# Four layers on one core: fill and drain of the pipeline rearranged, places of all side operations fitted anew

**Trace summary.** One profiled execution on the slowest core, in us unless ns is written; L12 is line 12 of the kernel. 1 busy time (PEld: TensorE's weight loads), 2 busy tenths in 40 slices (PEclk: granted clock), 3 DMA queues, 4 the chain that ended last, 5 costly groups with the idle time before them and its releaser, 6 DMA issues.

```text
span 5454.5 us, 54997 instructions
## 1 busy us (share of the span) xinstructions
PE 4531.0 (83%) x16792; PEld 2409.9 (44%) x16792; DVE 4640.3 (85%) x4711; ACT 3256.7 (60%) x5572; POOL 4057.9 (74%) x2838
## 2 busy tenths in 40 slices
PE   4678888888888898888888888888889888888765
PEld 1243444444444444444444444444444444444423
DVE  2729899998999999999999999899999999999373
ACT  2336566666666666666666666666666666666252
POOL 1818787887878888787788788787878878787172
PEclk8668899999999999998999999999999999998776
DMA  4616666676766666676666667676666667666161
GB/s 144 221 44 233 224 237 223 232 240 215 240 214 240 229 232 229 226 252 220 229 224 236 230 232 239 217 244 214 239 229 234 229 225 250 218 229 219 45 206 58
DMA packets 355068, 1164.54 MB, mean 214 GB/s; under 512 B 39355, under 2 KB 79348, under 8 KB 354774
## 3 DMA queue, kind: packets, MB, share of 16 engines
q1 hardware_dynamic: 310614, 1106.42, 59.9%
q10 hardware_dynamic: 44160, 54.60, 3.1%
HBM read 1140.78 MB, written 20.10 MB: 213 GB/s over the span
## 4 chain that ended last, share of the span: by engine, by line
PE 43%; DVE 19%; POOL 11%; issue 10%; ACT 9%; DMA 5%; SPq 1%; DVEq 0%; POOLq 0%; ACTq 0%
DVE hw L1039 8%; PE ps L926 7%; PE ps L698 6%; POOL hw L1057 6%; PE ps L1231 5%; PE ps L1277 5%; PE ps L1304 4%; DVE ps L1025 3%; PE ps L1222 3%; POOL hw L1064 3%; DMA cs<-bc_scratch 2%; PE ps L1139 2%; PE ps L1320 2%; ACT da L975 2%; DVE mx L1397 2%
## 5 line engine op out<-in xcount | busy, mean ns | idle before, releaser
L1057 POOL TENSOR_TENSOR hw<-hw,cs 128x1024 f32<-128x1024 f32 x1024 | 2413.1, 2357 | 668.9 <-DVE hw L1039 604.2
L1039 DVE TENSOR_TENSOR_SCAN hw<-da,ps 128x1024 f32<-128x1024 f32 x1024 | 2333.4, 2279 | 66.1 <-ACT da L975 23.5
L975 ACT ACTIVATE da<-dt,a_neg 128x510 f32<-128x510 f32 x2048 | 1332.0, 711 | 175.2 <-DVE hw L1039 171.9
L1064 POOL TENSOR_TENSOR hw<-hw 128x512 f32<-128x512 f32 x1024 | 1298.1, 1268 | 66.3
L926 PE MATMUL ps<-hw,ident 128*128 128x512 f32 x2048 | 1177.7, 680 | 172.7 <-POOL hw L1064 172.7
L1025 DVE TENSOR_TENSOR ps<-ps,bs 128x1024 f32<-128x1024 f32 x1024 | 1255.9, 1226 | 38.8 <-ACT ps L989 11.3
L926 PEld LDWEIGHTS ps<-hw,ident 128*128 128x128 f32 x2048 | 398.6, 212 | 621.8 <-issue 322.6
L698 PE MATMUL ps<-hT,w_in 128*128 128x512 f32 x1024 | 532.7, 657 | 67.8 <-DVE dt L886 47.8
L1372 ACT ACTIVATE pts<-ps 128x512 f32<-128x512 f32 x512 | 278.5, 593 | 428.5 <-PE ps L1304 428.5
L1397 DVE TENSOR_REDUCE mx<-ps 128x2 f32<-128x512 f32 x512 | 330.9, 680 | 164.2 <-PE ps L1277 163.7
L1277 PE MATMUL ps<-k,q 32*128 32x256 f32 x2048 | 347.1, 464 | 106.1 <-DVE mx L1397 106.1
(11 more groups left out here) (178 smaller groups left out, 5296.6 us busy)
## 6 DMA issues: line engine op xcount, KB each, us to landing
bs<-bc_scratch SPq DMA_DIRECT2D x1024, 512.0 KB, 4.3
cs<-bc_scratch SPq DMA_DIRECT2D x1024, 512.0 KB, 4.9
taps<-taps_scratch SPq DMA_DIRECT2D x32, 512.0 KB, 5.6
xhat<-in_x ACTq DMA_DIRECT2D x16, 512.0 KB, 7.7
gate<-gates_scratch ACTq DMA_DIRECT2D x64, 128.0 KB, 5.1
x_b<-in_x ACTq DMA_DIRECT2D x16, 512.0 KB, 6.6
x_scratch<-x_b ACTq DMA_DIRECT2D x16, 512.0 KB, 2.9
x_c<-x_scratch ACTq DMA_DIRECT2D x16, 512.0 KB, 6.5
```

The source lines that it names most:

```text
L975: ins = nc.scalar.activation(da[q % (AHEAD + 1)][:, k, :, 1:S], dt_[:, c, :].rearrange("p (b s) -> p b s", b=GB)[:, :, 1:S], ACT.Exp, scal ...
L1039: nc.vector.tensor_tensor_scan(tile[:, :, :].rearrange("p n t -> p (n t)"), da[s % (AHEAD + 1)][:, :, :, :].rearrange("p n b s -> p (n b s)"),
L1057: nc.gpsimd.tensor_tensor(tile[:, :, :], tile[:, :, :], cs[s % C_RING][:, :, :], ALU.mult)\
L1064: nc.gpsimd.tensor_tensor(tile[:, 0, :], tile[:, 0, :], tile[:, 1, :], ALU.add)\
```

**Starting point.**

- time, median of 3 runs: 5471.16 us (5450.6 to 5473.3)
- the profiled execution: 5456.22 us, span 5454.5 us
- DVE busy: 4640.3 us (85%)
- PE busy: 4531.0 us (83%), mean granted clock 0.89
- POOL busy: 4057.9 us (74%)
- ACT busy: 3256.7 us (60%)
- scan on DVE: product with B, recurrence: 1255.9 + 2333.4 us, 1024 of each
- chain that ended last: PE 43%, DVE 19%, POOL 11%, issue 10%, ACT 9%

**Task.**

```python
# state-space layer (layers 0 and 2), per sequence
h = layernorm(x) * (1 + scale) + shift
xm, z = split(h @ W_in);  u = silu(conv4(xm))
dtr, Bm, Cm = split(u @ W_xp);  dt = softplus(dtr @ W_dt + b_dt)
for t:  hst = hst * exp(dt[t] * A) + (dt[t] * u[t]) * Bm[t];  y[t] = sum(hst * Cm[t])
x = x + gate * (((y + u * D) * silu(z)) @ W_out)
# attention (layer 1)
att = softmax(q @ k.T + mask);  y = att @ v
x = x + silu(layernorm(y) * (1 + scale) + shift) @ W_out + b_out
# linear attention (layer 3)
y = softmax(q) @ (softmax_over_tokens(k).T @ v);  x = x + ... (the same tail)
```

**Change tried.** The order of the segments is now a list, `PLAN`, with tables of places of its own for the segments at both ends; the tables of the steady segments have new numbers throughout. In the fill, scan 0 of group 1 follows scan 0 of group 0 directly, and its segment holds back0, attn_a, attn_b and front1 of group 0. In the drain, scan 1 of group 14 has back0, attn_a, attn_b and front1 of group 15 beside it, and scan 1 of group 15 follows. Between two scans of the same layer `flush` issues the last steps of the first. The waits on what came before in a shared buffer are rewritten for the new order. The copy ahead of the moments of each norm is left out. The rows of the biases and the mask were 2 partitions high and are now 128 high, all but two of them zero. `keep_result` moved from front1 to mid1.

```diff
+def even(i):
+    return step((0, i), [("attn_b", i - 1), ("front1", i - 1)],
+                [("rest0", i), ("back1", i - 2), ("lin_a", i - 2), ("mid1", i - 1)], "even")
+def odd(i):
+    return step((1, i - 1), [("back0", i), ("attn_a", i), ("front0", i + 1)],
+                [("rest1", i - 1), ("lin_b", i - 2), ("mid0", i + 1)], "odd")
+PLAN = [odd(-1),
+        step((0, 0), [("front0", 1)], [("rest0", 0)], "first"),
+        step((0, 1), [("back0", 0), ("attn_a", 0), ("attn_b", 0), ("front1", 0)],
+             [("mid0", 1), ("rest0", 1), ("mid1", 0)], "second"),
+        odd(1)]
+for _i in range(2, NG - 1):
+    PLAN += [even(_i), odd(_i)]
+PLAN += [even(NG - 1),
+         step((1, NG - 2), [("back0", NG - 1), ("attn_a", NG - 1), ("attn_b", NG - 1), ("front1", NG - 1)],
+              [("rest1", NG - 2), ("lin_b", NG - 3)], "last_but_one"),
+         step((1, NG - 1), [], [("back1", NG - 2), ("mid1", NG - 1), ("rest1", NG - 1), ("lin_a", NG - 2),
+                                ("lin_b", NG - 2)], "last"),
+         step(None, [], [("back1", NG - 1), ("lin_a", NG - 1), ("lin_b", NG - 1)], "end")]
...
+def prior(l, g):
+    if l == 0:
+        return (1, g - 2) if g >= 2 else (0, g - 1) if g else None
+    return (0, g + 1) if g + 1 < NG else (1, g - 1)
...
         def ln_moments(dve, ln, pc, n, tiles, tag=""):
             dve.wait_ge(pc.of("st" + tag), pc.upto(n, "st" + tag))
-            nc.vector.tensor_copy(ln.spare, one_col[:, 0:1])
...
-                             row.unsqueeze(1).broadcast_to([2, RB, D]), start=True, stop=False,
+                             row.unsqueeze(1).broadcast_to([P, RB, D]), start=True, stop=False,
...
-                                 mb[0:2, :].unsqueeze(1).broadcast_to([2, 2, S]), start=True, stop=False,
+                                 mb[:, :].unsqueeze(1).broadcast_to([P, 2, S]), start=True, stop=False,
...
+        def flush(eng, e, l, g):
+            if e == "pe":
+                for q in (STEPS - 2, STEPS - 1):
+                    reduce(eng, l, g, q)
+            elif e == "pool":
+                times_c(eng, l, g, STEPS - 1)
+                add_pair(eng, l, g, STEPS - 1)
+            elif e == "dve":
+                gated(eng, l, g, IC - 1)
...
+        def segment(eng, e, k):
+            scan_now, _, _ = PLAN[k]
+            scan_then = PLAN[k - 1][0] if k else None
+            follows = scan_now is not None and scan_then is not None and scan_now[0] != scan_then[0]
+            if scan_then is not None and not follows:
+                flush(eng, e, *scan_then)
...
+            streams = [scan] + [lane_pieces(eng, e, k, lane) for lane in range(2)]
```

Two of the tables, before and after (a place of -100 is ahead of the scan's first step):

```diff
-    "attn_a": { "pe": [6.8, 7.467, 7.633, ... 18.3, 19.8, 20.55, 20.8],
+    "odd":    "attn_a": { "pe": [6.8, 8.8, 9.05, ... 18.1, 18.767, 19.033],
+    "second": "attn_a": { "pe": [2, 3.7, 3.9, ... 18.767, 19.033, 21.8],
+              "attn_b": { "pe": [22.633, 22.967, 25.6, ... 29.073, 29.118, 29.164],
+              "mid0":   { "pe": [-100.857, -100.714, -100.571, -100.429, -100.286, -100.143],
```

**Outcome.** Change in run time: -1.4%.

| | before | after |
|---|---|---|
| median | 5460.88 us (4 runs, 5448.15 to 5473.3) | 5385.15 us (4 runs, 5373.13 to 5402.86) |
| ratio | | 0.9864, 95% interval 0.9834 to 0.9893 |
| span of the profiled execution | 5454.5 us | 5401.1 us |
| DVE busy, share of span | 4640.3 us, 85% | 4656.6 us, 86% |
| fill, to the first step of the fourth scan segment | 700.9 us | 658.9 us |

The last three lines are worked out from the starts of the recurrence in the two traces (a segment begins with its first one). The two ends, fill and drain, gave 42 and 32 us; the steady part gave nothing and grew by 20 us, although the copies are gone.

What follows compares the result with a forecast made beforehand. VectorE was taken to set the pace while a scan runs. From 5,471 us, 116 for both ends, 22 for copies and 30 for new places were subtracted, giving 5,303; predicted 5,300 us, range 5,215 to 5,390.

Steps and rivals of the forecast that it cites:

- the new order of the fill: First scan segments: side work of a segment without a scan moves under a scan; claimed 54 us gained.
- that of the drain: Last scan segments: side work of a segment without a scan moves under a scan; claimed 62 us gained.
- the copies left out: VectorE, ahead of the moments: 76 copies in 2,400 us at 142 ns, some 22 us saved over the kernel.
- the new places of the operations in the steady segments: Steady part: places fitted anew recover some idle time, longest named 55.7 us before the maxima; 30 us taken.
- the bias and mask matmuls with 128 instead of 2 rows: TensorE's bias and mask matmuls made 128 rows high; counted as nothing.
- The sum for the other side: Slower case, chance 0.04: new places suit worse, some 28 steady segments grow 8 us each, crowded ones take 270; about 5,580 us.
- both crowded segments: One segment at each end with both attention pieces and the following front under one scan; estimated 220 us each.
- The step: The prediction's reasoning for this change, with its estimates for both ends, copies, rows and places; faster given 0.92.

**Why the forecast was too large: one term of the wrong sign, one two to four times too big, one missed.**

The forecast was 5,300 us: 54 us from the new order of the fill, 62 from that of the drain, 22 from the copies left out, 30 from the new places of the operations in the steady segments, nothing from the bias and mask matmuls with 128 instead of 2 rows. The measured parts ("segments" is worked out from the starts of the recurrences in the traces, the rest are differences of median times):

| part | forecast | measured |
|---|---|---|
| fill | -54 us | -42 to -48 us (segments) |
| drain | -62 us | -15 us with the copies and the 2-row matmuls, -28 to -32 us with neither (segments); -49 to -58 us by the medians of the latter |
| copies | -22 us | about -14 us (5,404 against 5,391 us) |
| bias and mask matmuls with 128 rows | 0 | -46 us (5,391 against 5,344 us) |
| new places in the steady segments | -30 us | +41 to +50 us (5,344 against 5,385 and 5,394 us) |

**Main cause.** The places fitted anew for the steady segments were to win 30 us and cost 41 or more. With the old tables of these segments put back alone, the changed kernel takes 5,344 us, 121 us below the kernel before (5,465); with the new ones it takes 5,385 and, measured again, 5,394 us. That is 71 to 80 of the 95 us that are missing from the forecast gain of 171. The ends come next: with the new fill and drain alone the kernel takes 5,404 us, a gain of 61 where 116 were forecast. The rows, set to nothing, gave 46 us back. Without them the time would have been some 5,431 us (an estimate, 5,385 + 46), so that 5,385 us lies inside the stated range, 5,215 to 5,390, is luck. The sum for the other side does not come out either: its own terms (28 segments 8 us longer each, both crowded segments 270 instead of 220 us) give 5,471 + 224 - 16 - 22 = 5,657 us and not 5,580.

**The new places: wrong sign.** The step said that they would recover some of VectorE's idle time, up to 55.7 us before the maxima. I looked at named waits alone. Over the 27 steady segments VectorE's time can be split, from the starts and durations of all its instructions: with the old places 4,096 us of durations, less 217 us of overlap, plus 30 us of gaps under 0.1 us, plus 270 us of longer waits, 4,180 us in all; with the new ones 4,098 - 194 + 39 + 288 = 4,231 us. So 32 of the 51 us are lost between neighbours, and 18 us are waits. This is an account of two traces; no run changed one of the two alone. The timeline of VectorE in the changed kernel shows the first kind:

```profile
743.00 1.23 DVE L1220 TENSOR_TENSOR ps<-ps,bs 128x1024 f32<-128x1024 f32 x1
744.14 0.68 DVE L1203 TENSOR_TENSOR dtx<-ps,sz 128x512 f32<-128x512 f32 x1
744.74 2.27 DVE L1234 TENSOR_TENSOR_SCAN hw<-da,ps 128x1024 f32<-128x1024 f32 x1
747.05 1.23 DVE L1220 TENSOR_TENSOR ps<-ps,bs 128x1024 f32<-128x1024 f32 x1
748.31 2.29 DVE L1234 TENSOR_TENSOR_SCAN hw<-da,ps 128x1024 f32<-128x1024 f32 x1
```

The product (L1220) and the recurrence (L1234) wait for each other. Next to each other they stand 0.03 us apart: 747.05 + 1.23 = 748.28, and the recurrence starts at 748.31. With a side operation between them each starts some 0.08 us before its forerunner ends: 744.14 against 744.23, 744.74 against 744.82. An operation that depends on its neighbour thus pays about 0.117 us more (medians: 35 ns after the end against 82 ns before it). The tables' new places leave 67 of the 126 slots between scan operations of two segments empty, the old ones 51: 16 x 13.5 pairs of segments x 0.117 us are 25 us of the 32. The second kind is seen in the waits of the steady part, with the old places

```profile
DVE mx L1516 <- PE ps L1396: 61.8, 54, 3.2
DVE dt L1005 <- ACT dt L940: 47.2, 30, 2.0
DVE ps L1144 <- DMA bs<-bc_scratch: 20.5, 26, 2.1
```

and with the new ones

```profile
DVE mx L1592 <- PE ps L1472: 131.0, 132, 3.2
DVE ps L1220 <- DMA bs<-bc_scratch: 53.3, 45, 2.5
DVE stats L819 <- DMA xhat<-in_x: 21.2, 9, 4.7
DVE dt L1081 <- ACT dt L1016: 17.7, 18, 1.1
```

The waits for dt shrink by 30 us and several short ones go, but the maxima, placed closer together (295 instead of 188 of the 432 follow another maximum directly), wait 69 us more for TensorE's scores, and the product 33 us more for its slice of B. That the closer places are the reason is not shown by a run of its own. That the overlap alone does not decide was shown by moving 13 operations per pair of segments into empty slots: it won 23 us between neighbours back, lost 146 us to waits, and the kernel took 5,523 us.

**The rows: a term that I set to nothing.** With the old steady tables and no copies, the same kernel needs 5,344 us with 128 rows and 5,391 us with 2. The 128-row matmul is no shorter; behind 2 rows the next weight load starts 0.43 us after the matmul's own, behind 128 rows 0.22 us (medians of the steady part, granted clock 1.00); what the 128 rows give back lies on both sides of the matmul. From the traces, in the steady part, a bias matmul starts 70 ns before its forerunner's end with 2 rows and 351 ns before it with 128, and the fourth matmul behind it ends 1,557 and 1,446 ns after its start (medians). That is about 0.39 us each, and for 224 of them in the kernel, an estimate of 88 us of TensorE. The maxima then wait 62 (the first line above) instead of 88 us,

```profile
DVE mx L1516 <- PE ps L1396: 88.3, 67, 3.7
```

and the drain, a chain through TensorE, takes 507.4 instead of 518.6 us. No row read for the forecast shows the neighbours of this matmul; its mean duration (0.50 us with 2 rows, 0.64 with 128) speaks for the other sign.

**The ends: mechanism right, drain mis-sized.** The step estimated 220 us for a segment with both attention pieces, and about 20 us between two scans of one layer; no row of the kernel before shows either. The fill's segment took 211.7 us and the gap before it 27.0 us, close to that. The drain's took 226.5 us and its gap 46.7 us: from the start of that scan to the start of the last one 273 us, against 298 us before. It is one chain of waits from end to end. From the second attention piece's queries to the last scan's first step the changed kernel takes 139 us (5,024 to 5,163), the one before took 134 us (5,075 to 5,209); the chain was only started earlier, since it could not begin until the first piece had ended at 5,015. As the trace reads, three things lengthen it. The scores of its second attention piece take 26 us (5,038 to 5,065) against 19 us in the fill, though the mean granted clock is no lower there (0.70 against 0.63): recurrences and products of the scan run between its maxima. The half that follows takes 32 us (5,068 to 5,100) against 20 us, at a granted clock of 0.55 against 1.00. The third is a buffer that a layer's scans share, dt times u: by the kernel's source it is not written for the last scan before the scan before it has gone through its output projection, and TensorE's order puts that projection ahead of the last scan's dt, as its timeline in the gap shows.

```profile
5139.47 3.69 PE L1334 MATMUL ps<-w_out,dtx 128*128 128x256 f32 x16 [0.88 <-DVE dtx L1203]
5144.84 3.72 PE L1334 MATMUL ps<-w_out,dtx 128*128 128x256 f32 x16 [1.68 <-DVE x_c L1380]
5150.12 3.64 PE L917 MATMUL ps<-u,w_xp 128*96 128x512 f32 x8 [1.56 <-issue]
5154.57 1.12 PE L908 MATMUL ps<-xd,w_dt 97*128 97x512 f32 x2 [0.81 <-ACT xd L1027]
```

The projection (L1334, 10.7 us up to the start of L917) lies between two scans now; before, it ran beside the attention piece. What each of the three is worth was not measured by itself, and neither was why the drain's gain differs between 15 us (copies and 2 rows) and 28 to 32 us (neither).

**The copies: an upper bound taken for the gain.** A copy lasts 142 ns, but it overlaps what stands behind it. VectorE before:

```profile
784.73 0.15 DVE L628 COPY small<-one_col 128x1 f32<-128x1 f32 x1
784.80 0.24 DVE L630 BATCH_NORM_AGGREGATE mv<-stats 128x2 f32<-128x6 f32 x2
```

The moments start 0.07 us after the copy's start, so 160 copies are worth some 10 us, an estimate, and 14 us as measured, a difference inside the intervals of the two runs.

**What to carry to other kernels.**

A small matmul is priced by what its neighbours lose, not by its duration: look at when the weight load behind it starts. On an engine that runs in order, count side operations between dependent neighbours as well as the named waits, and try a refit of an order apart from all else: here it took back a third of what the rest of the change had won (41 of 121 us). A serial chain that is moved under other work ends no earlier than its first link lets it start, so measure from link to link before taking the empty stretch as the gain.

**What the runs showed of the hardware that I had not expected.**

- A 2-row matmul among 128-row ones keeps the next weight load out for 0.72 us instead of 0.17 us at a granted clock of 0.50, and for 0.43 instead of 0.22 us (medians) at 1.00.
- Two VectorE operations that depend on each other stand 117 ns further apart than two that don't (35 ns after the end against 82 ns before it). The Trainium skill, "VectorE: DVE Perf Modes", The DRAIN you can't avoid, says that the semaphore between operations costs nothing extra, measured on a row of eight copies; for operations that wait for their neighbour the timelines here differ, and they decide.
- One addition placed ahead of a recurrence instead of behind it, 0.275 of a step away by its place, with the moments that lead up to it one slot later, brought 60 us of waits over 14 of them (4.3 us each).
